# Second layer's middle weights loaded in another stage, two PSUM banks per expert product, and the combining stage's work spread over other engines

### What is the reference?

```python
x = x + tanh(g_xattn[0]) * L0_xattn(layernorm(x), ctx, ctx, mask)
x = x + tanh(g_ffn[0]) * L0_ffn(layernorm(x), ...)      # relu(x W1 + b1) W2 + b2, top 2 of 8
x = x + tanh(g_xattn[1]) * L1_xattn(layernorm(x), ctx, ctx, ...)
#   ifg = concatenate([q, k, v]); here k = v = ctx
#   ig = ifg @ igate_w.T + igate_b;  fg = ifg @ fgate_w.T + fgate_b; then the gated attention
x = x + tanh(g_ffn[1]) * L1_ffn(layernorm(x), ...)      # gelu(.. W1), gelu(.. W2) 512x512, W3
```

### What does the change do?

The loads leave the first expert layer and become 32 loads of 256 KB in the gated attention, issued one per tile without a wait. Every expert product gets a second PSUM bank. In the combining stage GpSimd normalises x itself, ScalarE copies the turned tiles and the gates out of PSUM, the context is turned straight from its buffer, the weights for k and v are added once (both multiply the context), and VectorE keeps the combination and the statistics, with no lead between its steps.

```diff
@@ experts
-            pmm = [ps(st, f"pm{n}_f{l}") for n in range(L + 1)]
+            pmm = [[ps(st, f"pm{n}{k}_f{l}") for k in range(2)] for n in range(L + 1)]
...
-                            wait(pe, s_in[n + 1], i)
+                            wait(pe, s_in[n + 1], i - 1)
...
-                        wait(pe, s_y, i)
+                        wait(pe, s_y, i - 1)
...
-                @block.sync
-                def _(sp):
-                    for n, (to, frm) in enumerate(loads):
-                        sp.wait_ge(s_t, 8 * n + 3)
-                        sp.dma_start(to, frm).then_inc(s_ld, 16)
@@ combining stage, gpsimd
-                def root(i, k, h):
+                def normed(i, k, h):
                     g.wait_ge(s["var_ready"], i + 1)
-                    g.tensor_tensor(mo[:, 1:2], mv[:, k, 1:2], half[:], ALU.pow)
-                    g.tensor_copy(mo[:, 0:1], mv[:, k, 0:1]).then_inc(s["rstd_ready"], 1)
-                skewed(B, [(1, root)])
+                    g.tensor_tensor(mvx[:, i, 1:2], mvx[:, i, 1:2], half[:], ALU.pow).then_inc(s["rstd_ready"], 1)
+                    wait(g, s["turned"], i - 1)
+                    g.wait_ge(s["rstd_ready"], i + 1)
+                    g.tensor_scalar(xn[:, k, :], xs[:, i, :], mvx[:, i, 0:1], mvx[:, i, 1:2], ALU.subtract, ALU.mult).then_inc(s["xn_ready"], 1)
+                skewed(B, [(0, normed)])
@@ vector
+                v.tensor_tensor(wkv[:], wgate[:, 1, :], wgate[:, 2, :], ALU.add).then_inc(s_wkv, 1)
...
-                skewed(B, [[(1, combine), (-1, normed), (-2, turned), (-3, gates)]])
+                skewed(B, [(0, combine)])
@@ tensor
-                    nc.tensor.transpose(pT[:, P:2 * P], cT_in[:, k, :], ident).then_inc(s["turned"], 1)
+                    nc.tensor.transpose(pT[:, P:2 * P], cx[:, i, :], ident)
...
-                    for r in range(3):
-                        last = nc.tensor.matmul(pG[:, 0:2 * NH1], xT[:, k, min(r, 1), :], wgate[:, r, :], start=r == 0, stop=r == 2)
+                    nc.tensor.matmul(pG[:, 0:2 * NH1], xT[:, k, 0, :], wgate[:, 0, :], start=True, stop=False)
+                    nc.tensor.matmul(pG[:, 0:2 * NH1], xT[:, k, 1, :], wkv[:], start=False, stop=True).then_inc(s["gates_mm"], 1)
-                skewed(B, [(-1, turn), (-2, gate)])
+                skewed(B, [(0, turn), (-1, gate)])
@@ scalar
-                def context(i, k, h):
...
+                def turned(i, k, h):
+                    act.wait_ge(s["turned"], i + 1)
+                    wait(act, s["gates_mm"], i - 1)
+                    nc.scalar.activation(xT[:, k].rearrange("p a s -> p (a s)"), pT[:, 0:2 * P], ACT.Copy).then_inc(s["xT_ready"], 1)
...
+                skewed(B, [(0, turned), (-1, gates)])
@@ gated attention, sync
+                    e, c = i // FC, i % FC
+                    sp.dma_start(w12[:, e, c], w12_d[e, c * P:(c + 1) * P, :]).then_inc(s_w11, 16)
+                skewed(B, [(-4, sp_xn(sp, o, 1)), (0, weights)])
```

More of the change, by code:

```diff
@@ L712, in build, with experts @@
     route(0)
-    def experts(l, hidden, w_out, fn, layer0, loads=()):
+    def experts(l, hidden, w_out, fn, layer0):
         L = len(hidden)
@@ L732, in experts @@
             s_t = sem(st, f"turned_f{l}")
-            s_ld = sem(st, f"loaded_f{l}") if loads else None
             s_in = [sem(st, f"input_ready{n}_f{l}") for n in range(L + 1)]
@@ L766, in stage @@
                             pe.wait_ge(s_w[n], i + 1)
-                            wait(pe, s_in[n + 1], i)
+                            wait(pe, s_in[n + 1], i - 1)
                             for f in range(FC):
-                                to = pmm[n][:, f * P:(f + 1) * P]
+                                to = pmm[n][k][:, f * P:(f + 1) * P]
                                 for c in range(chunks):
@@ L778, in output @@
                         pe.wait_ge(s_w[L], i + 1)
-                        wait(pe, s_y, i)
+                        wait(pe, s_y, i - 1)
                         for c in range(FC):
-                            last = mm(pmm[L][:, 0:P], act_in[L][:, k, c * P:(c + 1) * P],
+                            last = mm(pmm[L][k][:, 0:P], act_in[L][:, k, c * P:(c + 1) * P],
                                       wb[L][:, k, c * P:(c + 1) * P], start=c == 0, stop=c == FC - 1)
@@ L792, in stage @@
                             for f in range(FC):
-                                last = nc.scalar.activation(act_in[n + 1][:, k, f * P:(f + 1) * P], pmm[n][:, f * P:(f + 1) * P], fn,
+                                last = nc.scalar.activation(act_in[n + 1][:, k, f * P:(f + 1) * P], pmm[n][k][:, f * P:(f + 1) * P], fn,
                                                             bias=bb[n][:, k, f:f + 1])
@@ L825, in result @@
                         wait(v, s_o[k], 16 * h)
-                        v.tensor_tensor(y[:, k, :], pmm[L][:, 0:P], bb[L][:, k, :], ALU.add).then_inc(s_y, 1)
+                        v.tensor_tensor(y[:, k, :], pmm[L][k][:, 0:P], bb[L][:, k, :], ALU.add).then_inc(s_y, 1)
                     skewed(NT, [(L + 1, inputs)] + [(L - n + 1, weights(n)) for n in range(L + 1)] + [(0, result)])
-                @block.sync
-                def _(sp):
-                    for n, (to, frm) in enumerate(loads):
-                        sp.wait_ge(s_t, 8 * n + 3)
-                        sp.dma_start(to, frm).then_inc(s_ld, 16)
-                    if loads:
-                        sp.wait_ge(s_ld, 16 * len(loads))
-    experts(0, [(w01, 1)], w02, ACT.Relu, 0, [(w12[:, e], w12_d[e].rearrange("(c p) f -> p c f", p=P)) for e in range(E)])
+    experts(0, [(w01, 1)], w02, ACT.Relu, 0)
     w11 = wts[:, 0:E * F].rearrange("p (e f) -> p e f", e=E)
@@ L850, in build @@
         yg = sb(st, "yg_b", [P, 2, TOPK, P])
-        tmp = sb(st, "tmp_b", [P, P])
-        st6 = sb(st, "st6_b", [P, 6])
-        mv = sb(st, "mv_b", [P, 2, 2])
+        tmp = sb(st, "tmp_b", [P, 2, P])
+        st6 = sb(st, "st6_b", [P, 2, 6])
         xn = sb(st, "xn_b", [P, 2, P])
         xT = sb(st, "xT_b", [P, 2, 2, P])
-        cT_in = sb(st, "cT_in", [P, 2, P])
-        s_ctx = sem(st, "ctx_copied_b")
+        wkv = sb(st, "wkv_b", [P, 2 * NH1])
+        s_wkv = sem(st, "weights_added_b")
         pT, pG = ps(st, "pT_b"), ps(st, "pG_b")
@@ L872, in _ @@
             def _(g):
-                def root(i, k, h):
+                def normed(i, k, h):
                     g.wait_ge(s["var_ready"], i + 1)
-                    mo = mvx[:, bass.ds(i, 1), :].rearrange("p a n -> p (a n)")
-                    g.tensor_tensor(mo[:, 1:2], mv[:, k, 1:2], half[:], ALU.pow)
-                    g.tensor_copy(mo[:, 0:1], mv[:, k, 0:1]).then_inc(s["rstd_ready"], 1)
-                skewed(B, [(1, root)])
+                    g.tensor_tensor(mvx[:, i, 1:2], mvx[:, i, 1:2], half[:], ALU.pow).then_inc(s["rstd_ready"], 1)
+                    wait(g, s["turned"], i - 1)
+                    g.wait_ge(s["rstd_ready"], i + 1)
+                    g.tensor_scalar(xn[:, k, :], xs[:, i, :], mvx[:, i, 0:1], mvx[:, i, 1:2], ALU.subtract, ALU.mult).then_inc(s["xn_ready"], 1)
@@ L880, in _ @@
+                skewed(B, [(0, normed)])
             @block.vector
             def _(v):
+                v.tensor_tensor(wkv[:], wgate[:, 1, :], wgate[:, 2, :], ALU.add).then_inc(s_wkv, 1)
                 def combine(i, k, h):
                     v.wait_ge(s_g[k], 16 * (h + 1))
-                    xv = xs[:, bass.ds(i, 1), :].rearrange("p a d -> p (a d)")
-                    wv = wt[:, bass.ds(i, 1), :].rearrange("p a n -> p (a n)")
                     ch = Chain(v, s["norm_step"], i, 3)
-                    yield from ch.step(v.scalar_tensor_tensor(tmp[:], yg[:, k, 0, :], wv[:, 0:1], xv, ALU.mult, ALU.add))
@@ L888, in combine @@
-                    v.scalar_tensor_tensor(xv, yg[:, k, 1, :], wv[:, 1:2], tmp[:], ALU.mult, ALU.add).then_inc(s["x_added"], 1)
+                    yield from ch.step(v.scalar_tensor_tensor(tmp[:, k, :], yg[:, k, 0, :], wt[:, i, 0:1], xs[:, i, :], ALU.mult, ALU.add))
+                    v.scalar_tensor_tensor(xs[:, i, :], yg[:, k, 1, :], wt[:, i, 1:2], tmp[:, k, :], ALU.mult, ALU.add).then_inc(s["x_added"], 1)
                     yield
-                    wait(v, s["x_added"], i + 1)
-                    yield from ch.step(v.bn_stats(st6[:], xv))
@@ L892, in combine @@
-                    wait(v, s["rstd_ready"], i - 1)
-                    yield from ch.step(v.bn_aggr(mv[:, k, :], st6[:]))
+                    v.wait_ge(s["x_added"], i + 1)
+                    yield from ch.step(v.bn_stats(st6[:, k, :], xs[:, i, :]))
+                    yield from ch.step(v.bn_aggr(mvx[:, i, :], st6[:, k, :]))
                     ch.end()
[L895 to L915, removed]
@@ L916, in _ @@
-                skewed(B, [[(1, combine), (-1, normed), (-2, turned), (-3, gates)]])
+                    v.tensor_scalar(mvx[:, i, 1:2], mvx[:, i, 1:2], LN_EPS, None, ALU.add).then_inc(s["var_ready"], 1)
```

(33 more changed lines are left out.)

### What did one profiled run look like?

The page is one execution under the profiler, slowest core; times in us unless marked ns, Lnnn a source line. Parts: engine busy times, 40 slices in busy tenths (PEclk is TensorE's granted clock), DMA queues, the critical chain, the costliest instruction groups (busy, mean ns, idle before and its releaser), DMA issues. The chain is left out here.

```text
span 1242.9 us, 29813 instructions
## 1 busy us (share of the span) xinstructions
PE 1029.9 (83%) x9929; PEld 837.5 (67%) x9929; DVE 807.0 (65%) x2991; ACT 529.8 (43%) x1477; POOL 559.0 (45%) x810
## 2 busy tenths in 40 slices
PE   2899999984677777859689998479999999999991
PEld 1455556552566676748544444259999999999991
DVE  4799999977455555569758778745455555555543
ACT  1576666651243333411156665124444444444440
POOL 2344444511476667634146665114444444444430
PEclk9899999995699989965589999569999999999996
DMA  6311111000123223212001120000000000000106
GB/s 176 91 37 36 39 38 38 17 15 4 60 81 111 79 78 116 45 56 72 18 23 48 50 61 23 7 14 25 25 27 25 25 27 25 26 25 27 25 18 209
DMA packets 65926, 60.34 MB, mean 49 GB/s; under 512 B 16464, under 2 KB 53552, under 8 KB 65776
## 3 DMA queue, kind: packets, MB, share of 16 engines
q1 hardware_dynamic: 48544, 39.40, 10.5%
q0 software_dynamic: 9088, 18.63, 5.3%
q10 hardware_dynamic: 8144, 0.42, 0.5%
HBM read 42.82 MB, written 15.60 MB: 47 GB/s over the span
## 5 line engine op out<-in xcount | busy, mean ns | idle before, releaser
L771 PE MATMUL pm_f<-in_f,w_f 128*128 128x128 f32 x3408 | 416.8, 280 | 12.7 <-ACT in_f L793 11.3
L771 PEld LDWEIGHTS pm_f<-in_f,w_f 128*128 128x128 f32 x3408 | 400.8, 195 | 21.0 <-issue 17.4
L793 ACT ACTIVATE in_f<-pm_f,b_f 128x128 f32<-128x128 f32 x852 | 243.5, 369 | 377.9 <-PE pm_f L771 377.9
L818 DVE COPY w_f<-wts 128x512 f32 (+1 forms) x355 | 212.4, 601 | 128.0 <-issue 107.9
L747 POOL DMA_INDIRECT results<-y_f,dst x142 | 144.4, 1017 | 243.5 <-DVE y_f L826 227.8
L743 POOL DMA_INDIRECT xg_f<-normed,src x142 | 171.4, 1207 | 131.1 <-issue 38.6
L781 PE MATMUL pm_f<-w_f,in_f 128*128 128x128 f32 x1136 | 153.7, 279 | 1.0 <-DVE y_f L826 1.0
L781 PEld LDWEIGHTS pm_f<-w_f,in_f 128*128 128x128 f32 x1136 | 141.9, 196 | 1.3 <-ACT in_f L793 1.3
L826 DVE TENSOR_TENSOR y_f<-pm_f,b_f 128x128 f32<-128x128 f32 x142 | 40.9, 288 | 133.8 <-PE pm_f L781 132.0
L417 DVE TENSOR_REDUCE mx<-p 128x4 f32<-128x512 f32 x128 | 82.3, 684 | 8.0 <-PE p L512 7.1
L759 PE MATMUL pt_f<-cf,xg_f 128*128 128x128 f32 x142 | 43.0, 303 | 51.2 <-DMA xg_f<-normed,src 50.8
(11 more groups left out here) (234 smaller groups left out, 1738.0 us busy)
## 6 DMA issues: line engine op xcount, KB each, us to landing
wts<-in_L_ffn_W SPq DMA_DIRECT2D x8, 1024.0 KB, 5.4
wts<-in_L_ffn_W SPq DMA_DIRECT2D x24, 256.0 KB, 3.2
normed<-xn SPq DMA_DIRECT2D x64, 64.0 KB, 1.5
yg_b<-results SPq DMA_DIRECT2D x32, 128.0 KB, 2.0
wts<-results SPq DMA_DIRECT2D x8, 512.0 KB, 6.7
xg_f<-normed,src POOLq DMA_INDIRECT x142, 2.9
results<-y_f,dst POOLq DMA_INDIRECT x142, 2.3
wts<-in_L_ffn_W SPq DMA_DIRECT2D x1, 2048.0 KB, 8.6
```

What stands on the lines that cost most here:

```text
L771: last = mm(to, wb[n][:, k, c * F + f * P:c * F + (f + 1) * P], act_in[n][:, k, c * P:(c + 1) * P], start=c == 0, stop=c == chunks - 1)
L793: last = nc.scalar.activation(act_in[n + 1][:, k, f * P:(f + 1) * P], pmm[n][:, f * P:(f + 1) * P], fn, bias=bb[n][:, k, f:f + 1])
L818: v.tensor_copy(wb[n][:, k, :], frm)
```

### How long did it take before?

| | us |
|---|---|
| median of 3 runs | 1247.61 (1245.79 to 1248.34) |
| profiled execution: its time, its span | 1244.72, 1242.9 |
| first expert layer, first gather to the combining stage's first load | 318.9 to 540.3 |
| the 8 weight loads in it, first and last issue | 326.2 to 491.4 |
| combining stage: TensorE busy in 540 to 604, granted clock | 53.18 of 64.00, 0.50 |
| gated attention: TensorE, VectorE busy in 640 to 700, DMA share | 54.39, 47.97 of 60.00, 0.17 |
| second expert layer: TensorE busy in 900 to 1200, granted clock | 300.00 of 300.00, 1.00 |

### Did it help?

New time over old: 0.9727, so faster.

The changed kernel takes 1210.66 us (median of 4 runs, 1210.0 to 1211.89), the kernel before 1246.7 us beside it (1238.36 to 1248.34). The ratio is 0.9727, 95% interval [0.9694, 0.9761]. The forecast was 1213 us, 1203 to 1225.

A forecast was written before the change was run, and what follows sets the result against it. It took GpSimd's indirect DMAs to bound the first expert layer and TensorE the second and the combining stage. 1247.6 - 22 (loads) - 12 (combining stage) - 1 (bank) gave about 1213 us, range 1203 to 1225.

The forecast's parts named there:

- 22 us for moving the eight weight loads out of the first expert layer: First expert layer: 3.0 us lost with each 1 MB load, 24 us for eight, counted as 22 us.
- 12 us in the combining stage: Combining stage: the round falls by 0.37 us, 12 us for 32 sequences.
- 1 us for the second PSUM bank: Expert layers: the second bank adds nothing in the first layer and at most 1 us in the second.
- Loads hold up gathers: First expert layer: behind a 1 MB load the next two gathers need 8.91 us instead of 5.14, and TensorE idles.
- 3.0 us go with each load: First expert layer: loads stand 8 tiles and 23.6 us apart; 8 undisturbed tiles make 20.6 us.
- the 2.57 us: First expert layer: undisturbed spacing of two gathers, a scatter between them, set by GpSimd's issue of indirect DMAs.
- The second bank in the first layer: First expert layer: it removes TensorE's wait for ScalarE but adds nothing, as GpSimd's 2.57 us stays the bound.
- TensorE sets the round of 1.87 us: Combining stage, half clock: six weight loads for three gate products take 1.40 us; a product less takes 0.47 us off.
- The estimate of 1.5 us for GpSimd's two steps: Combining stage: GpSimd's power, 0.60 us, and normalisation, 0.797 us elsewhere, with the semaphore between them take 1.5 us.
- The loads' new place: Gated attention: its tiles wait for compute and not for DMA, so the 8 MB of weights cost nothing there.
- the forecast's rival: Gated attention: 32 loads disturb stores and operands, 1.3 us each, 42 us, about 1255 us; chance 0.02 of slower by over 0.2%.

### Why was the prediction right, and where its steps were wrong?

The forecast said 1213 us, 35 us less than before: 22 us for moving the eight weight loads out of the first expert layer, 12 us in the combining stage, 1 us for the second PSUM bank. The kernel took 1210.66 us. Direction and total were right, but the split was not, and one step named the wrong engine. That the total came within 3 us is partly luck: the loads were booked 10 us too high, the bank 4 us too low, and the sum starts from 1247.6 us, where the kernel before took 1243.05 us when it was timed again beside the experiments.

**The main cause.** The kernel is faster because eight 1 MB loads no longer hold up the first expert layer's gathers (12 us), because the combining stage's round fell once VectorE was relieved and a gate product taken off (12 us), and because the second bank shortens both expert layers, mostly at their start (5 us). Moving the loads alone took the kernel from 1243.05 to 1230.93 us, 12.1 us less, ratio 0.9902 [0.9872, 0.9933]; with the loads put back the changed kernel took 1222.96 us, 12.3 us more. The combining stage fell from 68.0 to 56.0 us, 12.0 us. The second bank alone took 4.9 us off, ratio 0.9958 [0.9936, 0.9980]. That makes 29 us; between the medians of 1246.7 and 1210.66 us lie 36 us. The kernel before spread from 1237 to 1248 us, and beside the experiments its median was 1243.05 us, 32.4 us above the changed kernel; the last 3 us are within that spread and stay unplaced. How much of it is in the first expert layer can be seen in two profiles with the same code there: 221.4 and 215.4 us. That is also why the profiles show 19.2 us less in this layer and not the 14 us of loads and bank together.

**Loads hold up gathers: the mechanism was right, the size was not.** The step "3.0 us go with each load", 22 us in the sum, was the mis-sized term: 12 us for eight loads are 1.5 us each. It took the spacing of loads (8 tiles in 23.6 us) and subtracted 8 tiles at 2.57 us, which is about the shortest spacing of two gathers. With the loads gone, 59 gathers were issued in 160 us, 2.7 us each; with them it was 54 to 56. GpSimd's DMA instructions took 0.99 and 1.05 us in the mean, where the gathers that the 2.57 us was read from took 0.97. So a share of what was booked on the loads was everyday variation, and the 23.6 us came from a profile whose first expert layer was the longest of those seen with the loads in it (221.4 us; the others took 214.4 to 218.4). What a load does is seen in the changed kernel with the loads put back: TensorE idle for 2.03 us at a gather, then a transpose of 0.42 us instead of 0.27, a late result, and GpSimd waiting 1.42 us for it. The granted clock between 340 and 500 us was 0.93 to 0.97 in the four kernels with the loads in this layer and 1.00 in the three without, of which 0.5 is the 1.2 GHz level and 1.0 the 2.4 GHz level. The Trainium skill, "DMA: Bandwidth & Descriptors", section "SWDGE vs HWDGE vs iDMA", says that DMAs issued from GpSimd and those issued from SyncE run on the same 16 DMA engines, in different queues that each engine serves in turn. By that rule a gather's packets share the engines with a 1 MB load, and the traces agree: in the same stretch TensorE's longest wait for a gather was 3.7 to 4.0 us in the four kernels with the loads in this layer, and 1.6 to 2.1 us in the three without.

**The second bank in the first layer: right for the running pipeline, missed at the start.** Without the loads GpSimd sets the pace with one bank or two: 120.11 us busy of 160 with one, 121.09 with two, 59 gathers each. What the forecast left out is the filling of the pipeline, when TensorE is at half clock and, with one bank, waits for ScalarE (1.11 us before one tile's product in the trace of before, not there after). In the first 12.7 us of the stage the granted clock was 0.50. From first gather to first scatter passed 12.7 us before and 11.1 us after. The second layer took 407.3 to 407.8 us in three kernels with one bank and 403.9 to 404.4 us in four with two, 3.4 us less, and most of it at the start too: from its first gather to its first scatter passed 21.5 us before and 18.7 us with the bank alone. Together 5 us, not 1.

**The combining stage: right sum, wrong engine.** "TensorE sets the round of 1.87 us" was the step that failed. VectorE set it. With a gate product less and nothing else changed, the round stayed at 1.86 us, TensorE's weight loads idled 0.62 us in it instead of 0.19, and the whole moved by a ratio of 0.9983 [0.9962, 1.0004]. In the trace of before VectorE's eight instructions leave no idle time in a round, while TensorE showed 0.19 us in each, which the forecast read past:

```profile
558.89 0.42 DVE L908 COPY xT_b<-pT_b 128x256 f32<-128x256 f32 x1
...
559.23 0.28 DVE L891 BATCH_NORM_STATS2 st_b<-xs 128x6 f32<-128x128 f32 x1
...
559.43 0.16 DVE L914 COPY gall<-pG_b 128x16 f32<-128x16 f32 x1
...
559.55 0.18 DVE L893 BATCH_NORM_AGGREGATE mv_b<-st_b 128x2 f32<-128x6 f32 x1
...
559.76 0.15 DVE L895 TENSOR_SCALAR mv_b<-mv_b 128x1 f32<-128x1 f32 x1
559.85 0.35 DVE L901 TENSOR_SCALAR xn_b<-xs,mvx 128x128 f32<-128x128 f32 x1
...
560.11 0.35 DVE L887 SCALAR_TENSOR_TENSOR tmp_b<-yg_b,wt,xs 128x128 f32<-128x128 f32 x1
...
560.49 0.35 DVE L888 SCALAR_TENSOR_TENSOR xs<-yg_b,wt,tmp_b 128x128 f32<-128x128 f32 x1
...
560.76 0.42 DVE L908 COPY xT_b<-pT_b 128x256 f32<-128x256 f32 x1
...
561.29 0.18 PEld L924 LDWEIGHTS pT_b<-cf,xn_b 128*128 128x128 f32 x1 [0.19 <-issue]
```

The round fell because VectorE gave three of its eight instructions away; the product taken off mattered then, as TensorE was next: with three products in the changed kernel the round was 1.80 us and the stage 64.8 us. So the product alone took 1.7 us off the stage, the moved work alone 3.2 us, and both together 12.0 us. The estimate of 1.5 us for GpSimd's two steps was right (0.56, 0.18 and 0.80 us, which overlap a little; 1.50 us measured), and it sets the new round. The forecast's 12 us took 0.37 us from each of 32 rounds; the trace has 9.6 us in the rounds (GpSimd's 32 powers started 1.85 us apart in the mean before and 1.54 us after) and the rest at the stage's two ends, so that the sum met 12.0 us so closely is luck in part.

**The loads' new place: right.** The gates and the gated attention took 176.5 us before and 176.8 us after; over all seven kernels it was 176.0 to 176.8 us with the loads there and 175.6 to 176.8 us without. Nothing there waits for a gather, and the forecast's rival, in which each load holds a tile back by 1.3 us, did not appear.

### What carries over to other kernels?

A transfer that nobody waits for cost 1.5 us a piece here in a stage whose pace hangs on short DMAs, and nothing measurable in one where compute sets the pace: try such transfers there. The cost of a disturbance is measured against the mean of undisturbed rounds, not against the best round. And before an engine is called the bound of a loop, look for its idle time in one round: an engine that waits in each round, as TensorE did here for 0.19 us, is not the bound even if it is nearly full, and work taken from it gives nothing until the bound is relieved. No idle time does not prove the opposite. In the changed kernel VectorE had none and GpSimd, with 0.18 us between its two dependent steps, set the round of 1.50 us; with three products VectorE kept to 1.48 us a round while the loop took 1.80 us. Ask which engine the others wait for, and whether a full engine is running ahead of it.

### What did the runs show of the hardware that was not expected?

In the changed combining stage VectorE's `scalar_tensor_tensor` on two SBUF operands took 0.454 us in the median, against 0.351 us for the same instruction before:

```profile
L879 DVE SCALAR_TENSOR_TENSOR xs<-yg_b,wt,tmp_b x32: 351/454/473, 523.0 to 569.7; 128x128 f32<-128x128 f32 x32
```

In one of the stage's steady rounds it starts at 547.03 and takes 0.47 us, 0.12 us into GpSimd's normalisation (546.91, 0.80 us). In the kernel with three gate products, where the two engines' rounds differ in length and their overlap shifts from round to round, it took 0.35 us in the median and 0.48 us at most; and ten of GpSimd's 32 normalisations, each overlapped by an instruction of this kind, took 0.86 to 0.94 us instead of 0.80. The Trainium skill, "SBUF — State Buffer", section "SBUF: two separate sides", has VectorE instructions with two SBUF inputs and GpSimd instructions that read SBUF contend for one pair of ports, the loser waiting for the whole instruction. The traces agree that the pair slows one of them, by up to 0.13 us for VectorE's and 0.14 us for GpSimd's; but VectorE's instruction ended at 547.50, before GpSimd's at 547.71, so it did not wait for all of it. That these ports are the reason was not tested by a run of its own.
